# Scores of a linear-attention and MoE kernel: one product per 32 keys with all later queries, WO in plain float32

## The diff under test

Each block of 32 keys is now multiplied in one product with all queries of its sequence from those keys on, for the first half of a sequence with the whole second half behind its own (up to 256 columns), so that a sequence takes 16 products rather than 24. For this q stands in eight scaled pieces rather than five, over a table of powers that reaches to 255, and k in one rather than two. WO's product is one plain float32 product of og, which is no longer split; og has two buffers. Before the loop q and k of the first pair come ahead of v, and the powers that are not needed are not computed. In the expert pages the last group's routing steps stand one page earlier. The diff, cut:

```diff
@@ layout of q @@
-QB = [4 * sum(WIDE[:j]) for j in range(BLOCKS)]
-QB128 = 4 * sum(WIDE)
-QW = QB128 + 2 * P
-KB128 = GT
+QB = [sum(WIDE[:j]) + P * j for j in range(BLOCKS)]
+QTILE = sum(WIDE) + P * BLOCKS
+QW = 4 * QTILE
...
-        wo_hi = sb("wo_hi", [P, PAIRS, D], F32R)
-        wo_lo = sb("wo_lo", [P, PAIRS, D], F32R)
+        wo = sb("wo", [P, PAIRS, D])
-        pow_all = sb("pow_all", [P, PAIRS, BLK // 2 + 129])
+        pow_all = sb("pow_all", [P, PAIRS, 2 * P])
-        og = sb("og", [P, GT])
+        og_all = sb("og", [P, 2, GT])
+        og = og_all[:, 0, :]
...
@@ order of the weight chunks; w_out by one plain DMA, no longer split @@
-        chunks = [(w_in, wi_h, wi_l, j * CH) for j in (3, 0, 1, 2)]
-        chunks += [(w_out, wo_h, wo_l, c) for c in range(0, CH, CHUNK)]
+        chunks = [(w_in, wi_h, wi_l, j * CH) for j in (0, 1, 3, 2)]
         chunks += [(w_in, wi_h, wi_l, j * CH + CHUNK) for j in (3, 0, 1, 2)]
...
-        uses = [("z", 0)] + [("v", m) for m in range(TG)] + [("q", 0), ("k", 0), ("g", 0)]
+        uses = [("z", 0), ("q", 0), ("k", 0)] + [("v", m) for m in range(TG)] + [("g", 0)]
...
-            uses += [(kind, LAST) for kind, at in (("y", 0), ("u", 3), ("logits", 4), ("counts", 7)) if at == i]
+            uses += [(kind, LAST) for kind, at in (("y", 0), ("u", 2), ("logits", 3), ("counts", 6)) if at == i]
...
@@ GpSimd: sends of the last group @@
-                if j == 7:
+                if j == 6:
@@ ScalarE @@
-            def og_upper(n):
-                act.wait_ge(og_raw, n + 1)
-                if n:
-                    act.wait_ge(wo_done, n)
-                nc.scalar.activation(og_hi[:], og[:], ACT.Copy).then_inc(og_high, 1)
...
                 evac_scores(n, 0)
+                if n == 0:
+                    evac_gate(0)
...
-                if n:
-                    og_upper(n - 1)
-            og_upper(N - 1)
...
@@ TensorE: WO @@
-                pe.wait_ge(og_ready, n + 1)
+                pe.wait_ge(og_raw, n + 1)
-                three(ps_y[:], wo_hi[:, p, :], wo_lo[:, p, :], og_hi[:], og_lo[:], start=(p == 0),
-                      stop=(p == PAIRS - 1)).then_inc(wo_done, 1)
+                nc.tensor.matmul(ps_y[:], wo[:, p, :], og_all[:, n % 2, :], start=(p == 0),
+                                 stop=(p == PAIRS - 1)).then_inc(wo_done, 1)
@@ TensorE: scores of one sequence @@
-                    for key in range(0, P, BLK):
-                        k0 = KB128 + b * P + key
-                        for r in range(2):
-                            nc.tensor.matmul(sc[key:key + BLK, b, r, P:2 * P], kv[head(r), n % 2, k0:k0 + BLK],
-                                             qv[head(r), n % 2, QB128 + b * P:QB128 + (b + 1) * P],
-                                             start=True, stop=True)
                     for t in range(2):
                         for j in range(BLOCKS):
-                            key, q0 = BLK * j, QB[j] + (2 * b + t) * WIDE[j]
-                            k0 = b * SEQ + t * P + key
+                            key, w = BLK * j, WIDE[j] + (P if t == 0 else 0)
+                            k0, q0 = b * SEQ + t * P + key, (2 * b + t) * QTILE + QB[j]
                             for r in range(2):
-                                mm = nc.tensor.matmul(sc[key:key + BLK, b, r, 2 * t * P + key:2 * t * P + P],
+                                s0 = 2 * t * P + key
+                                mm = nc.tensor.matmul(sc[key:key + BLK, b, r, s0:s0 + w],
                                                       kv[head(r), n % 2, k0:k0 + BLK],
-                                                      qv[head(r), n % 2, q0:q0 + WIDE[j]], start=True, stop=True)
+                                                      qv[head(r), n % 2, q0:q0 + w], start=True, stop=True)
@@ TensorE: before the loop @@
-                for m in range(TG):
-                    value(m)
-                for j in range(3):
-                    pe.wait_ge(lo_done, 2 + j)
-                    proj(0, "qkg"[j])
+                proj(0, "q")
+                pe.wait_ge(lo_done, 2)
+                proj(0, "k")
+                pe.wait_ge(lo_done, 3)
+                for m in range(2):
+                    value(m)
                 for n in range(N):
                     scores(n, 0)
+                    if n == 0:
+                        for m in range(2, TG):
+                            value(m)
+                        pe.wait_ge(lo_done, 4)
+                        proj(0, "g")
...
@@ VectorE @@
             def gated(n):
-                if n:
-                    dve.wait_ge(og_ready, n)
+                if n >= 2:
+                    dve.wait_ge(wo_done, n - 1)
...
-                nc.vector.tensor_tensor(og[:], ps_o[:], gate[:, n % 3, :], ALU.mult).then_inc(og_raw, 1)
+                nc.vector.tensor_tensor(og_all[:, n % 2, :], ps_o[:], gate[:, n % 3, :], ALU.mult).then_inc(og_raw, 1)
-            def og_lower(n):
-                dve.wait_ge(og_high, n + 1)
-                nc.vector.tensor_tensor(og_lo[:], og[:], og_hi[:].bitcast(F32), ALU.subtract).then_inc(og_ready, 1)
...
                     for j, w in enumerate(WIDE):
-                        dst = qv[:, n % 2, QB[j]:QB[j] + 4 * w].rearrange("c (a u) -> c a u", u=w)
-                        scaled(dst, raw[:, :, P - w:P], bias, pow_all[:, p:p + 1, 0:w].to_broadcast([P, 4, w]))
-                    dst = qv[:, n % 2, QB128:QB128 + NB * P].rearrange("c (b u) -> c b u", u=P)
-                    return scaled(dst, raw[:, 1:4:2, :], bias, pow_up[:, p:p + 1, 0:P].to_broadcast([P, NB, P]))
+                        tiles = qv[:, n % 2, 0:QW].rearrange("c (a u) -> c a u", u=QTILE)
+                        scaled(tiles[:, :, QB[j]:QB[j] + w], raw[:, :, P - w:P], bias,
+                               pow_all[:, p:p + 1, 0:w].to_broadcast([P, 4, w]))
+                        last = scaled(tiles[:, 0:4:2, QB[j] + w:QB[j] + w + P], raw[:, 1:4:2, :], bias,
+                                      pow_all[:, p:p + 1, w:w + P].to_broadcast([P, NB, P]))
+                    return last
...
-                    scaled(kv[:, n % 2, 0:GT].rearrange("c (a l) -> c a l", l=BLK),
-                           src.rearrange("c (a l) -> c a l", l=BLK), bias,
-                           mid_k[:, p:p + 1, :].to_broadcast([P, GT // BLK, BLK]))
-                    dst = kv[:, n % 2, KB128:KB128 + NB * P].rearrange("c (b u) -> c b u", u=P)
-                    return scaled(dst, src.rearrange("c (a u) -> c a u", u=P)[:, 0:4:2, :], bias,
-                                  pow_dn[:, p:p + 1, 0:P].to_broadcast([P, NB, P]))
+                    return scaled(kv[:, n % 2, 0:GT].rearrange("c (a l) -> c a l", l=BLK),
+                                  src.rearrange("c (a l) -> c a l", l=BLK), bias,
+                                  mid_k[:, p:p + 1, :].to_broadcast([P, GT // BLK, BLK]))
...
                 split_xn(0)
+                if not nl:
+                    chain(doubled_up(128, 111))
+                nc.vector.reciprocal(pow_all[:, :, 0:16], pow_dn[:, :, 112:128])
+                nc.vector.tensor_copy(mid_k[:, :, 0:16], pow_dn[:, :, 112:128])
+                chain(nc.vector.reciprocal(mid_k[:, :, 16:32], pow_up[:, :, 0:16]))
+                dve.wait_ge(small_in, 3 * 16)
+                versions(0)
                 for m in range(TG):
...
                     value_out(m)
...
-                versions(0)
...
-                    if n >= 2:
-                        og_lower(n - 2)
...
-            doubled([1, 2, 4, 8, 16, 32, 64])
+            for k in (1, 2, 4, 8):
+                doubled_up(k, k)
+                chain(doubled_down(k))
+            for k in (16, 32, 64):
+                chain(doubled_up(k, k))
```

More of the change, by code:

```diff
@@ L455, in network @@
         gain = sb("gain", [P, TG])
-        og_hi = sb("og_hi", [P, GT], F32R)
-        og_lo = sb("og_lo", [P, GT], F32R)
         y_sb = s.y_sb
@@ L511, in network @@
         og_raw = sem("og_raw")
-        og_high = sem("og_high")
-        og_ready = sem("og_ready")
+        wo_in = sem("wo_in")
         wo_done = sem("wo_done")
@@ L528, in network @@
         wi_h, wi_l = [w[:].rearrange("p a c -> p (a c)") for w in (wi_hi, wi_lo)]
-        wo_h, wo_l = [w[:].rearrange("p a c -> p (a c)") for w in (wo_hi, wo_lo)]
-        chunks = [(w_in, wi_h, wi_l, j * CH) for j in (3, 0, 1, 2)]
-        chunks += [(w_out, wo_h, wo_l, c) for c in range(0, CH, CHUNK)]
+        chunks = [(w_in, wi_h, wi_l, j * CH) for j in (0, 1, 3, 2)]
         chunks += [(w_in, wi_h, wi_l, j * CH + CHUNK) for j in (3, 0, 1, 2)]
@@ L536, in network @@
         a_flat = a_sb[:].rearrange("p w b r q -> p (w b r q)")
-        landing = [a_flat[:, i * CHUNK:(i + 1) * CHUNK] for i in range(6)]
+        landing = [a_flat[:, i * CHUNK:(i + 1) * CHUNK] for i in range(4)]
         landing += [v_sb[:, t, CHUNK:2 * CHUNK] for t in range(TG)]
         arrival = [(sem(f"chunk_in{n}"), 16) for n in range(FIRST)]
```

(54 more changed lines are left out.)

## What the kernel has to compute

```python
xn = layer_norm(layernorm(x)) * ln_gamma + ln_beta
Q, K, V = xn @ WQ.T + bQ, xn @ WK.T + bK, xn @ WV.T + bV       # 16 heads of 64
gate = silu(xn @ Wg.T + bg); alpha = sigmoid(alpha_logit)        # [16, 64]
def step(h, qkv):                                                # along the 256 rows
    h = alpha[None, :, :, None] * h + k[:, :, :, None] * v[:, :, None, :]
    return h, einsum('bhi,bhij->bhj', q, h)
u = layernorm(x); x = x + u + (o * gate) @ WO.T + bO
f = layernorm(x)                        # experts: top 2 of softmax(f @ Wr.T), weights normalised
x = x + sum_e gate_e * (silu(f @ W1[e].T) @ W2[e].T)
```

## Where the time went without the edit

| | |
|---|---|
| time, median of 3 runs | 378.64 us (378.26 to 378.94) |
| the profiled execution, its own time | 379.53 us |
| span of the profile | 377.7 us |
| granted TensorE clock, mean | 0.966 |
| PE busy | 322.5 us (85%), 4847 instructions |
| DVE busy | 247.3 us (65%), 668 instructions |
| ACT busy | 201.6 us (53%), 342 instructions |
| chain of waits, share by engine | PE 61%, DVE 19%, ACT 7%, DMA 5%, issue 5% |

### One profiled run, no edit

The page is one execution under the profiler, slowest core; times in us unless marked ns, Lnnn a source line. Parts: engine busy times, 40 slices in busy tenths (PEclk is TensorE's granted clock), DMA queues, the critical chain, the costliest instruction groups (busy, mean ns, idle before and its releaser), DMA issues.

```text
span 377.7 us, 12403 instructions
## 1 busy us (share of the span) xinstructions
PE 322.5 (85%) x4847; PEld 250.6 (66%) x4847; DVE 247.3 (65%) x668; ACT 201.6 (53%) x342; POOL 136.5 (36%) x238
## 2 busy tenths in 40 slices
PE   1368999999989999998999969997879987999910
PEld 0245667777766677766777746775679887999910
DVE  8667978778977987997797898877346611111106
ACT  6713765434697644678665425556376643555500
POOL 2473122222312157112218410312654577555520
PEclk9989999999999999999999998999989999999965
DMA  5920096687600001000001006000234717766137
GB/s 185 374 111 3 5 206 133 147 180 136 122 3 2 2 24 40 2 2 2 3 3 44 18 24 190 10 3 2 60 111 119 212 59 218 232 219 206 59 100 238
DMA packets 38108, 35.93 MB, mean 95 GB/s; under 512 B 3731, under 2 KB 29334, under 8 KB 37794
## 3 DMA queue, kind: packets, MB, share of 16 engines
q1 hardware_dynamic: 35058, 29.82, 29.5%
q0 software_dynamic: 2272, 4.24, 3.2%
q10 hardware_dynamic: 720, 1.05, 0.8%
HBM read 21.23 MB, written 14.32 MB: 94 GB/s over the span
## 4 chain that ended last, share of the span: by engine, by line
PE 61%; DVE 19%; ACT 7%; DMA 5%; issue 5%; SPq 2%; POOL 1%; DVEq 0%; POOLq 0%; ACTq 0%
PE ring L867 9%; PE sc L952 7%; PE ps_o L1040 7%; PE sc L939 7%; DVE qv L1192 6%; PE ring L869 6%; PE ring L868 6%; PE sc L975 5%; PE sc L983 4%; PE ps_o L1043 3%; DMA xs<-rows_hbm 2%; DMA v_sb<-back_hbm 2%; PE ps_y L867 2%; PE ring L880 2%; PE ps_y L869 1%
## 5 line engine op out<-in xcount | busy, mean ns | idle before, releaser
L675 POOL TENSOR_SCALAR_AFFINE_SELECT a_sb<-a_sb 128x256 f32<-128x256 f32 x128 | 50.3, 422 | 165.4 <-ACT a_sb L763 165.1
L1192 DVE SCALAR_TENSOR_TENSOR qv<-ring,bi,pow_all 128x256 f32<-128x256 f32 (+3 forms) x160 | 74.1, 530 | 17.7 <-PE ring L869 17.7
L763 ACT ACTIVATE a_sb<-sc 128x768 f32<-128x768 f32 x64 | 50.7, 806 | 42.4 <-PE sc L983 42.2
L754 ACT ACTIVATE gate<-ring,bi 128x512 f32<-128x512 f32 x32 | 22.1, 689 | 55.8 <-PE ring L869 55.8
L867 PE MATMUL ring<-xn_hi,wi_hi 128*128 128x512 f32 x96 | 45.4, 473 | 7.3 <-DVE v_sb L1155 5.0
L703 POOL DMA_INDIRECT back_hbm<-ys,xs x39 | 38.4, 985 | 36.0 <-ACT ys L785 33.6
L952 PE MATMUL sc<-w,ht 128*128 x312 | 42.6, 280 | 3.1 <-ACT ht L779 2.6
L1177 DVE COPY xt_page<-ring 128x128 f32<-128x128 f32 x39 | 11.2, 290 | 51.3 <-PE ring L930 51.2
L939 PE MATMUL sc<-xt_page,w_page 128*128 128x128 f32 x312 | 42.0, 278 | 0.8 <-issue 0.8
L952 PEld LDWEIGHTS sc<-w,ht 128*128 128x128 f32 x312 | 38.7, 195 | 4.1 <-issue 4.1
L1040 PE MATMUL ps_o<-a_sb,v_sb 128*64 128x256 f32 x256 | 40.3, 393 | 0.5 <-DVE og L1167 0.5
(11 more groups left out here) (158 smaller groups left out, 537.2 us busy)
## 6 DMA issues: line engine op xcount, KB each, us to landing
w_page<-in_w SPq DMA_DIRECT2D x39, 256.0 KB, 3.5
rows_hbm<-blank SPq DMA_DIRECT2D x8, 1040.0 KB, 7.7
xs<-rows_hbm SPq DMA_DIRECT2D x39, 65.0 KB, 3.0
w<-in_w SPq DMA_DIRECT2D x2, 1024.0 KB, 8.9
x_all<-in_x SPq DMA_DIRECT2D x4, 256.0 KB, 6.5
a_sb<-in_w_in SPq DMA_DIRECT2D x4, 256.0 KB, 4.2
v_sb<-in_w_in SPq DMA_DIRECT2D x4, 256.0 KB, 6.7
v_sb<-back_hbm SPq DMA_DIRECT2D x4, 256.0 KB, 6.1
```

The lines of the kernel that those rows point to most:

```text
L675: last = nc.gpsimd.affine_select(out=diag, in_=diag, compare_op=ALU.is_ge, fill=0.0, base=0, pattern=[[0, 2], [1, P]], channel_multiplier=-1)
L763: nc.scalar.activation(a_sb[:, n % 2, b, :, :], sc[:, b, :, 0:3 * P], ACT.Copy).then_inc(a_copied, 1)
L1192: return nc.vector.scalar_tensor_tensor(out=dst, in0=src, scalar=bias, in1=table, op0=ALU.add, op1=ALU.mult)
```

## Measured

The kernel now needs 3.8% more time.

The changed kernel takes 393.7 us (median of 4 runs, 392.6 to 395.39) against 378.79 us of the kernel before beside it (378.26 to 380.04): ratio 1.0383, 95% interval 1.0346 to 1.0421. It is 15 us slower. The forecast was 377.6 us, with a range up to 385.

The account below looks back on a forecast made before the run. It saw no single engine saturated in attention, PE and DVE handing two ring banks to and fro; -3 + 5 + 5 - 3 - 3.5 = +0.5, with -1.5 us for ACT, gave 377.6 us, range 371 to 385.

Parts of the forecast that it names:

- strongest case on the other side: Attention loop: the longer q versions hold the ring in every pair, 0.25 us each, and the time ends at 385 us.
- The longer q hides in a plain pair: Plain attention pairs: DVE waits over a microsecond for q, so its net +0.14 us a pair hides.
- It shows where PE waits for q to get a ring bank, before the logits and the counts: +5 us: Two pairs in each of three groups: q's end moves 1.2 us back, about +5 us after what og saves.
- +0.14 us a pair elsewhere: DVE, each pair: longer q less one k instruction adds 0.83 us, og's dropped low part saves 0.69 us.
- The start gains 3 us: Ahead of the loop: q before the v copies and tables, and shorter doubling, bring first scores some 3 us nearer.
- The scores gain 3 us through fewer instructions: Scores on PE: a third fewer instructions, same columns; 0.05 us granted 64 times, -3 us.
- WO costs 5 us, and ScalarE's freedom gives 1.5: WO's plain product: +0.15 us, 32 times, +5 us; ACT freed of og_hi, for which it waits on DVE: -1.5 us.
- The tail gains 3.5 us: Tail: og_hi and og_lo leave last y's chain (1.4 us), routing comes 2 us earlier: -3.5 us of a wait.

## Looking back

### Why the prediction was wrong

The main cause is the longer scaling of q on VectorE, eight pieces in 3.50 us instead of five in 2.32. With three of the pieces left out, and everything else of the change in place, the kernel took 376.3 us instead of 393.7; with the scores put back as they were (24 products, five q pieces, two k pieces), 375.7 us. So the pieces cost some 17 us, and the rest of the change gave 3 to 4 us (ratios 0.9906 and 0.9891 of the kernel before). The forecast had named this mechanism and priced it at +5 us, at six waits for a ring bank in the attention loop, and in its strongest case on the other side it ended at 385 us; the mechanism was right and its size was off by three times.

The step that failed is that the price of the longer q stopped at those six waits. At the start, where the forecast put -3 us, the first gated output og came 3.3 us later; the pairs in which VectorE also prepares the next rows were put at nothing and lost 1.9 us; and the sum has no term for the clock that falls behind a wait. The scores' -3 us, put on fewer instructions, was the other miss: they gained nothing. In all the sum said -1.0 us and the profiles show +13.8. Of the 14.8 us between them 6.3 lie up to the first og (-3 forecast, +3.3 measured), 5.9 from there to the last og (+5.5 forecast for scores, WO, q and ScalarE together, +11.4 measured) and 2.6 in the tail (-3.5 forecast, -0.9 measured).

Point by point:

- *The longer q hides in a plain pair.* Right. There PE is never kept waiting, and a pair takes 7.04 us with eight pieces as with five. The 0.16 us over the 6.88 us of before are WO's: with the plain WO alone a pair takes 7.04 us too.
- *It shows where PE waits for q to get a ring bank, before the logits and the counts: +5 us.* Right in place and, for the waits themselves, near in size: they went from 2.3 to 8.0 us. But the nine pairs around them lost 7.0 us against before and 9.1 us against the kernel without the three pieces, in which these waits were 0.7 us. What the forecast left out is that the clock can fall after such a wait: from the logits to the next q it was 7.46 us in one group, with a granted clock of 0.65 behind the wait, and 5.85 us in the next, with the clock whole.
- *+0.14 us a pair elsewhere.* Too small for the pairs in which VectorE also prepares the next group's rows: there q, k and the statistics or the low part of these rows stand ahead of og in VectorE's order, and og's own low part, which was saved, does not stand between them. Pairs 3, 8 and 16 lost 0.5, 0.9 and 0.5 us.
- *The start gains 3 us.* This term failed by most: the first gated output came 3.3 us later. The forecast stopped at the first scores, which did come 3.3 us earlier (23.33 against 26.60 us). The second pair's q did not: the v copies had only been moved behind the first q, and q started at 28.58 against 28.39 us. Then it ran 1.2 us longer, PE was busy for 2.24 us of the four in which it ran, and the next four had a granted clock of 0.57. With v put back ahead of q, and eight pieces, the first og still came 1.9 us later than before (41.27 against 39.37 us), so the longer q makes more of the loss than the order. With five pieces the new order does gain: with the scores put back the first og started at 37.76 us.
- *The scores gain 3 us through fewer instructions.* They gained nothing: 1.36 us for the scores and the first outs (the products of scores and v) behind them, with 24 products and with 16. The forecast had itself counted that the columns stay, and granted 0.05 us all the same. The Trainium skill, page "TensorEngine Tiling (Array Packing)", section "Key Properties", says that different tiles can load and multiply in parallel; the trace agrees, since a sequence's 2304 columns pass over eight tiles in 0.77 us where WO's 512 columns on the whole array take 0.86 us.
- *WO costs 5 us, and ScalarE's freedom gives 1.5.* The size on PE was right (0.16 us against 0.15 forecast). With the plain WO alone in the kernel before, the time changed by nothing that can be told (ratio 0.9979, 0.9937 to 1.0021), so what it costs came back elsewhere; that it came back through the chains of og_hi and og_lo, which are gone, is likely but not shown.
- *The tail gains 3.5 us.* From the last og to the end it was 108.1 us before and 107.2 us after, a gain of 0.9 us; but the same tail took 106.0 us with three q pieces left out, 105.9 with the scores put back and 104.6 with the start put back, gains of 2.2, 2.2 and 3.5 us. One profile each does not tell more closely what the tail gained, and 3.5 us is not ruled out.

How the 17 us divide between the waits themselves and the clock after them is not shown by a run of its own. An estimate from windows of 4 us: up to the last og the time lost to a granted clock below 1 (the missing share times the window) sums to 6.9 us in the changed kernel and 3.4 us in the one with three pieces left out, so the clock is some 3.5 us of the 15.9 us by which they differ there. The waits of PE that the profile lists from 24 us on sum to 17.3 and 7.4 us, 10 us more; some 2.5 us are left unassigned.

### What to carry to other kernels

Before a product is widened, ask what limits it: here, side by side in column groups, it was the 384 columns that the fullest group passes, and 16 products instead of 24 were worth nothing (1.36 us either way), while the copies that the wider product reads were paid on another engine. An operation that reads a shared bank is priced by every in-order wait that ends at its last piece, not by the sum of busy time: here VectorE's busy time rose by 2 us and the kernel's time by 15. And an earlier first step is worth only what it brings forward in the second round, so follow the new order until both orders have done the same work.

### What was unexpected of the hardware

In these runs a wait of TensorE that was lengthened from 2.3 to 3.5 us of VectorE's work cost again afterwards: the windows behind had a granted clock of 0.57 and 0.65, and a float32r pass that streams in 0.23 us took 0.43 us there. Whether it falls differs from one such wait to the next and between nearly the same kernels (pair 21: 8.54 us in the changed kernel, 9.99 us with its start put back), so that the cost of a wait has a spread of over a microsecond. And 24 products of a sequence (48 records) or 16 (32 records), with the same columns per group, took the same time to 0.01 us, scores and first outs together (1.36 and 1.35 us).
